# Turning the first tile's residual behind the soma gates in a recurrent gating kernel

### What is the reference?

```python
x = x + einsum('bnh,boh->bno', x, W[subject]) + b[subject]        # subject layer, the sum is y
ctx   = ema(y, tau_ctx)                                           # a scan over time
gated = y * sigmoid(einsum(concat[y, ctx], Wg) + bg)
mod   = 0.5 + sigmoid(gelu(y @ Wn1.T + bn1) @ Wn2.T + bn2)        # two rows
traces = [ema(gated * mod[d], tau[d]) for d in range(2)]          # two scans
temporal = sum(traces[d] * softmax(blend)[d])
gate = sigmoid(temporal @ Wtemp.T + btemp)
soma = gelu(y @ Wsoma.T + bsoma)
out  = (soma * gate) @ Wout.T
return y + layernorm(out) * gamma + beta
```

### What was edited?

For the first tile, ScalarE writes y + beta into `xraw` as it does for the later tiles, and the two turns stand behind the gates of the soma; the vector beta and GpSimd's additions go. The output weights land in other buffers. TensorE makes the first temporal layer with the high halves of the weights first and with their low halves last, and VectorE makes these low halves behind the last blended channel. Tile 2 is loaded after the second turn. In the third tile, the second subject's weight is split earlier on ScalarE and VectorE. One soma weight is split before the first y, and one split is moved behind the setting of the decays.

```diff
@@ sync
-            sp.wait_ge(xl, 2 * KT)
             for i in range(AT_OUT, END):
                 load_weight(i)
+            sp.wait_ge(w_lo, END)
             sp.dma_start(gamma_b[:], gamma.partition_broadcast(P)).then_inc(affine_in, 16)
-            sp.dma_start(beta_b[:], beta.partition_broadcast(P)).then_inc(affine_in, 16)
             residual(0)
-            sp.wait_ge(w_lo, END)
             load_x(2)
             spread_mod(1)
             store(0)
@@ tensor
+            def first_temporal_layer():
+
+                for k in range(KT):
+                    pe.wait_ge(w_hi, AT_TEMP + k + 1)
+                    pe.wait_ge(bl_lo, k + 1)
+                    for o in range(KT):
+                        if k == 0:
+                            pe.wait_ge(g_sum, o + 1)
+                        pe.matmul(psA[:, o], cols(wtemp, k, o)[HI], cts[:, tr_slot(k), HI], start=k == 0, stop=False)
+                        pe.matmul(psA[:, o], cols(wtemp, k, o)[HI], cts[:, tr_slot(k), LO], start=False, stop=False)
+                for k in range(KT):
+                    weights(AT_TEMP + k + 1)
+                    for o in range(KT):
+                        m = pe.matmul(psA[:, o], cols(wtemp, k, o)[LO], cts[:, tr_slot(k), HI],
+                                      start=False, stop=k == KT - 1)
+                        if k == KT - 1:
+                            m.then_inc(t_mm, 1)
@@ scalar
             def first_gates():
 
+                split_weight(AT_TEMP)
+                split_weight(AT_TEMP + 1)
+                gate(0, 0)
                 keep(0, 2)
-                gate(0, 0)
+                split_weight(AT_TEMP + 2)
+                split_weight(AT_TEMP + 3)
                 keep(0, 3)
+                act.wait_ge(y0_full, KT)
+                residual_with_beta(0)
+                gate(0, 1)
+                split_blend(0, 0)
                 split_out_weight(0)
                 split_out_weight(1)
-                gate(0, 1)
-                split_blend(0, 0)
+                gate(0, 2)
+                split_blend(0, 1)
                 split_out_weight(2)
                 split_out_weight(3)
-                gate(0, 2)
-                split_blend(0, 1)
                 gate(0, 3)
                 split_blend(0, 2)
...
                     soma_act(n + 1, 0)
+                    if boundary:
+                        second_weights_high()
                     soma_act(n + 1, 1)
-                if boundary:
-                    second_weights_high()
@@ gpsimd
-            add_beta(0)
@@ vector
             def traces(n, first=False, last=False):
...
-                    if first and c == 0:
-                        turn(n, 0, y)
-                    if c == 1 and not last:
-                        turn(n, 1, y if first else xraw)
+                    if c == 1 and not first and not last:
+                        turn(n, 1)
                 if not last:
                     y_low(n + 1, (0,))
                 blend_low(n, KT - 1)
+                if first:
+                    for i in range(AT_TEMP, AT_OUT + 2):
+                        split_weight(i)
                 if not last:
                     y_low(n + 1, (1, 2, 3))
...
                 context_lows(n + 1, (0, 1))
+                if first:
+                    dve.wait_ge(sg_lo, KT)
+                    turn(n, 0)
                 context_scans(n + 1, (2, 3))
+                if boundary:
+                    second_weights_low()
                 context_lows(n + 1, (2, 3))
+                if first:
+                    turn(n, 1)
...
             add_ctx(0, 0)
-            for i in range(AT_TEMP, AT_OUT):
-                split_weight(i)
             first_step()
```

More of the change, by code:

```diff
@@ L63, with build @@
 V_COLS = V_BN2 + 1
-def build(nc, x_t, ids, w_subj, b_subj, w_g, w_n1, w_soma, w_temp, w_out, vecs, gamma, beta, out):
+def build(nc, x_t, ids, w_subj, b_subj, w_g, w_n1, w_soma, w_temp, w_out, vecs, gamma, out):
     mod_dram = nc.dram_tensor("mod_rows", (D * N,), F32).ap()
@@ L108, in build @@
         gamma_b = sb("gamma_b", [P, E])
-        beta_b = sb("beta_b", [P, E])
+        spare = sb("spare", [P, E])
         vec = sb("vec", [P, V_COLS])
@@ L175, in build @@
         last_half, last_scaled, last_squared = (sem(f"last_{n}") for n in ("half", "scaled", "squared"))
-        turned, res_in, res_beta = sem("turned"), sem("res_in"), sem("res_beta")
+        turned, res_in = sem("turned"), sem("res_in")
         ln_squared, ln_scaled, ln_eps, ln_rstd, result = (
@@ L215, in staged @@
                 return stage[s], stage_in[s], 64 if s == 0 else 48
-            return xraw[:, i - AT_OUT], late_in[i - AT_OUT], 16
+            return [normed[:, 0], normed[:, 1], gamma_b[:], spare[:]][i - AT_OUT], late_in[i - AT_OUT], 16
         block = ctx.enter_context(nc.Block())
@@ L489, in first_gate_layer, with temporal_layer @@
                 odd_product(0, 3)
-            def temporal_layer(n, first=False):
+            def temporal_layer(n):
                 for k in range(KT):
-                    if first:
-                        weights(AT_TEMP + k + 1)
                     need(pe, bl_lo, n * KT + k + 1)
@@ L626, in step @@
                 subject_layer(n + 1, first)
-                temporal_layer(n, first)
+                if first:
+                    first_temporal_layer()
+                else:
+                    temporal_layer(n)
                 hidden(n + 1)
@@ L707, in full_y0, with make_y @@
                        .then_inc(y0_full, 1)
-            def make_y(n, b, first=False):
+            def make_y(n, b):
                 for o in range(KT):
@@ L713, in make_y @@
                 need(act, gated, n * KT)
-                if first:
-                    need(act, turned, n * KT)
                 for o in range(KT):
@@ L869, in last_gates, with temporal_gate @@
                 split_blend(n, 3)
-            def temporal_gate(n, i, last=False):
+            def temporal_gate(n, i, first=False, last=False):
                 need(act, t_mm, n * KT + i + 1)
@@ L876, in temporal_gate @@
                     need(act, result, n * KT)
+                elif first:
+                    act.wait_ge(w_lo, AT_OUT + 2)
                 else:
@@ L890, in second_weights_high, with finish_step @@
                     act.activation(wl0[:, k, HI], xraw[:, k], ACT.Copy).then_inc(w1_hi, 1)
-            def finish_step(n, boundary=False, before_last=False):
+            def finish_step(n, first=False, boundary=False, before_last=False):
                 for i in range(KT):
-                    temporal_gate(n, i)
+                    temporal_gate(n, i, first)
                 split_ctx(n + 1, (0,))
@@ L916, in first_step @@
                 first_gates()
-                make_y(1, 0, first=True)
+                make_y(1, 0)
                 split_blend(0, KT - 1)
-                finish_step(0)
+                finish_step(0, first=True)
             def step(n, b_next, boundary=False, before_last=False):
@@ L927, in step @@
                 gates(n, b_next)
-                finish_step(n, boundary, before_last)
+                finish_step(n, boundary=boundary, before_last=before_last)
             def last_step(n):
@@ L971, in _ @@
             split_weight(AT_N1)
-            for i in range(AT_SOMA, AT_SOMA + 2):
+            for i in range(AT_SOMA, AT_SOMA + 3):
                 split_weight(i)
@@ L975, in _ @@
             high_y0()
-            for i in range(AT_SOMA + 2, AT_SOMA + 4):
-                split_weight(i)
+            split_weight(AT_SOMA + 3)
             full_y0()
@@ L1019, in _ @@
         def _(pool):
[L1020 to L1025, removed]
             def inv_std(n, rows=KT):
@@ L1041, in _ @@
             pool.wait_ge(mh_done, 1)
-            pool.wait_ge(affine_in, 32)
-            add_beta(0)
             inv_std(0)
@@ L1195, in blend_low, with turn @@
                 minus(apart(cts[:, tr_slot(c), LO]), timed(tr0[:, c % 2]), apart(cts[:, tr_slot(c), HI])).then_inc(bl_lo, 1)
-            def turn(n, i, source=xraw, last=False):
+            def turn(n, i, last=False):
                 if last:
@@ L1206, in turn @@
                     parts = turning
-                if source is xraw and i == 0:
-                    need(dve, yb_done, n * KT)
+                if i == 0:
+                    need(dve, yb_done, (n + 1) * KT)
                 for j in range(PAIR):
-                    rows_j = source[:, :, j * HALF + i:(j + 1) * HALF:2]
+                    rows_j = xraw[:, :, j * HALF + i:(j + 1) * HALF:2]
                     dve.transpose(parts[:, :, j].rearrange("p b (k f) -> p b k f", k=KT),
@@ L1268, in gate_low, with gate_soma_and_scan @@
                 minus(xs_sgs[:, c, LO], gate_slots[c], xs_sgs[:, c, HI]).then_inc(sg_lo, 1)
-            def gate_soma_and_scan(n):
+            def gate_soma_and_scan(n, first=False, boundary=False):
                 context_scans(n + 1, (0,))
@@ L1305, in finish @@
```

(20 more changed lines are left out.)

### What does the profiler show before the change?

One profiled execution on the slowest core, in us unless ns is written; L12 is line 12 of the kernel. 1 busy time (PEld: TensorE's weight loads), 2 busy tenths in 40 slices (PEclk: granted clock), 3 DMA queues, 4 the chain that ended last, 5 costly groups with the idle time before them and its releaser, 6 DMA issues.

```text
span 539.4 us, 7941 instructions
## 1 busy us (share of the span) xinstructions
PE 521.9 (97%) x2834; PEld 452.9 (84%) x2834; DVE 458.3 (85%) x740; ACT 277.3 (51%) x521; POOL 35.8 (7%) x77
## 2 busy tenths in 40 slices
PE   8999689999999999999889999999999999999996
PEld 7898568898788988899668998889988898889875
DVE  6799999889967999649995899948997689989994
ACT  6868465641747346552374625654255632773252
POOL 0000003400002000110000100020000200002002
PEclk9999989999999999999999999999999999999998
DMA  7625302313003140061400404013120311005012
GB/s 246 241 80 158 70 9 78 119 41 86 33 0 117 40 117 0 11 186 41 117 1 0 142 17 117 1 70 86 32 85 0 118 41 40 0 2 156 2 39 80
DMA packets 32640, 37.93 MB, mean 70 GB/s; under 512 B 2770, under 2 KB 19666, under 8 KB 32610
## 3 DMA queue, kind: packets, MB, share of 16 engines
q1 hardware_dynamic: 32178, 37.14, 23.2%
q10 hardware_dynamic: 432, 0.41, 0.3%
HBM read 20.73 MB, written 8.42 MB: 54 GB/s over the span
## 4 chain that ended last, share of the span: by engine, by line
PE 58%; DVE 28%; ACT 6%; issue 3%; DMA 3%; POOL 1%; SPq 0%; DVEq 0%; POOLq 0%; ACTq 0%
PE psB L353 9%; PE psB L355 9%; PE psB L354 9%; DVE tr L1241 7%; PE psA L353 6%; PE psA L355 6%; PE psA L354 6%; PE psA L561 4%; PE psA L558 4%; PE psA L557 4%; DVE tr L1062 3%; DVE cts L1065 3%; DVE th L1062 3%; DVE tr L1169 2%; DMA xraw<-in_x_t 1%
## 5 line engine op out<-in xcount | busy, mean ns | idle before, releaser
L1241 DVE TENSOR_TENSOR_SCAN tr<-decay,tr_last,tr 128x512 f32<-128x512 f32 x64 | 78.5, 1269 | 0.0
L759 ACT ACTIVATE th<-th,half_b 128x512 f32<-128x512 f32 x32 | 23.1, 723 | 75.8 <-DVE th L1062 47.8
L353 PE MATMUL psA<-cts,wtemp 128*128 128x512 f32 x112 | 45.3, 404 | 9.9 <-DVE cts L1065 5.2
L1062 DVE SCALAR_TENSOR_TENSOR tr<-th,blend,mod 128x512 f32<-128x512 f32 x64 | 45.3, 749 | 1.3
L1065 DVE TENSOR_TENSOR cts<-tr,cts 128x512 fp32r<-128x512 f32 (+1 forms) x72 | 42.7, 594 | 4.2 <-ACT cts L736 2.0
L814 ACT ACTIVATE cts<-tr 128x512 fp32r<-128x512 f32 x32 | 21.5, 671 | 46.6 <-DVE tr L1250 46.6
L353 PE MATMUL psB<-xs_sgs,wl 128*128 128x512 f32 x116 | 45.2, 390 | 0.0
L354 PE MATMUL psB<-xs_sgs,wl 128*128 128x512 f32 x116 | 45.2, 390 | 0.0
L355 PE MATMUL psB<-xs_sgs,wl 128*128 128x512 f32 x116 | 45.1, 389 | 0.0
L354 PE MATMUL psA<-cts,wtemp 128*128 128x512 f32 x112 | 44.5, 397 | 0.0
L355 PE MATMUL psA<-cts,wtemp 128*128 128x512 f32 x112 | 44.3, 396 | 0.0
(11 more groups left out here) (243 smaller groups left out, 1449.4 us busy)
## 6 DMA issues: line engine op xcount, KB each, us to landing
out<-res SPq DMA_DIRECT2D x31, 256.0 KB, 2.2
xraw<-in_x_t SPq DMA_DIRECT2D x7, 1024.0 KB, 5.5
res<-normed SPq DMA_DIRECT2D x56, 128.0 KB, 2.7
mod<-mod_rows SPq DMA_DIRECT2D x8, 512.0 KB, 3.7
res<-in_w_g SPq DMA_DIRECT2D x4, 256.0 KB, 4.8
res<-in_w_temp SPq DMA_DIRECT2D x4, 256.0 KB, 3.4
xraw<-in_w_out SPq DMA_DIRECT2D x4, 256.0 KB, 3.3
xraw<-in_w_subj SPq DMA_DIRECT2D x1, 1024.0 KB, 5.5
```

The costliest lines, as they stand in the source:

```text
L353: pe.matmul(dst, w[HI], a[HI], start=start, stop=False)
L759: act.activation(th[:, o % 2], th[:, o % 2], ACT.Tanh, bias=half_b[:, V_BG + o:V_BG + o + 1], scale=0.5)\
L1062: return dve.scalar_tensor_tensor(out=dst, in0=a, scalar=s, in1=b, op0=op0, op1=op1)
L1241: dve.tensor_tensor_scan(buf, decay[:, 1 + d:2 + d].to_broadcast([P, N]), buf, tr_last[:, d, c:c + 1], ALU.mult, ALU.add).then_inc(trace, 1)
```

### How long did it take before?

| | |
|---|---|
| time, median of 3 runs (lowest, highest) | 541.02 us (540.62, 541.08) |
| profiled execution: its time, and its span | 541.45 us, 539.4 us |
| busy: TensorE, VectorE, ScalarE, GpSimd | 97%, 85%, 51%, 7% |
| chain that ended last: TensorE, VectorE, ScalarE | 58%, 28%, 6% |
| TensorE's waits from 44 to 100 us | 4.5 us once for VectorE's th (L1062), 1.8 us in two for its cts (L1065) |
| TensorE's waits from 100 us to the end | 3.4 us in two, at 268 and 273 us, for VectorE's cts (L1065) |
| granted TensorE clock from 65 to 70 us, from 70 to 75 us | 0.50, 0.81 of full speed; 1.00 from 75 to 520 us |
| GpSimd's additions of beta (L1025) | 89.97 to 97.04 us |

### What was predicted before the run?

VectorE's chain into the second tile was taken as the bound: 1.1 us later through tile 2's load, up to 2 us more through queued stores. Forecast 542.7 us, between 540.4 and 544.8; faster 0.2, same 0.24, slower 0.56.

### Did it help?

New time over old: 1.0029, so close to no change.

The changed kernel takes 542.87 us (median of 15 runs, 541.60 to 544.27) where the kernel before takes 541.02 us. The ratio is 1.0029, with a 95% interval from 1.0022 to 1.0036: slower by about 1.6 us by that ratio, and by 1.85 us between the medians.

A forecast was written before the change was run, and what follows sets the result against it.

The forecast's parts named there:

- The gain in the first tile counts only if the second tile keeps it, and there VectorE's chain sets the time: Second tile: last blended channel arrives at 142.4 us, TensorE starts on it at 142.45, so VectorE's chain sets the time.
- VectorE and TensorE reach the soma gates 2.5 us sooner: First tile: with two turns and four low halves moved behind, both engines reach the soma gates some 2.5 us sooner.
- Without GpSimd's additions of beta the context lows end about 1 us sooner: Next tile's context low halves on VectorE: about 1 us more gain without GpSimd, ending near 88.1 instead of 91.55 us.
- The second turn can't start before 95 us, because it overwrites what the first four copies still read, and ends near 97.1: VectorE's second turn: waits for four copies to land, starts no sooner than 95 us, ends near 97.1; load at 99.7.
- The load alone puts the chain back by 1.1 us, and the stores behind it by up to 2 us more: Tile 2's load lands at 105.2 us, last blended channel at 143.6, 1.1 us later; queued modulations and stores up to 2 more.
- The earlier split of the second subject's weight brings nothing: Boundary to the second sequence: no gain, since the load of tile 4 at 228.08 us follows the modulation.

### Why was the prediction right?

The prediction was 542.7 us, and 542.87 was measured. The main cause of the loss is that the late turns put copies into the chain that carries the second tile. Tile 2's load goes out at 99.2 us instead of 82.0, the row of modulations lands behind it, the four stores of tile 0 leave together behind that, the norm that feeds them waits for the residual copies, and VectorE's first turn in the second tile waits for the last store until 111.88 us instead of starting at 110.00. With the load cut to 64 KB, the rest of tile 2's input left out, and the norm freed of its wait for the residual copies, the otherwise same kernel took 539.39 us: 3.5 us less than the changed kernel and 1.7 us less than the kernel before. No run takes both waits away with the whole load in place.

- *The gain in the first tile counts only if the second tile keeps it, and there VectorE's chain sets the time.* Right. TensorE came to the third blended channel of the second tile some 1.8 us sooner than before, waited 1.87 us for it, and started on the last one at 144.31 us instead of 142.45.
- *VectorE and TensorE reach the soma gates 2.5 us sooner*, an estimate without a sum. Too little for VectorE: its first gate began at 79.42 instead of 83.07 us, and its context lows ended 4.5 us sooner, where 3.5 was forecast. TensorE ended its first temporal layer only about 1.6 us sooner; it was granted half clock (0.50) from 70 to 75 us, in the midst of that layer.
- *Without GpSimd's additions of beta the context lows end about 1 us sooner.* Right for these: one that took 1.45 us beside GpSimd took 0.42. The two scans behind them gained 2.05 us more, 2.42 instead of 4.47 us, which the prediction left out; the second turn's wait for the first copies, until 94.06 us, swallowed it. The Trainium skill's "GPSIMD Engine Reference" says, in its table of the engine's properties, that GpSimd shares its interfaces to the on-chip memory with VectorE, with contention where a VectorE instruction has two inputs there; the trace agrees for these.
- *The second turn can't start before 95 us, because it overwrites what the first four copies still read, and ends near 97.1.* Right: it waited until 94.06 and ended at 96.2, after which the load went out at 99.2, forecast 99.7.
- *The load alone puts the chain back by 1.1 us, and the stores behind it by up to 2 us more.* The sum is right and its parts are incomplete. Behind the load, ScalarE ended y + beta, which the turn reads, at 110.83 us instead of 109.89, 0.94 us later, and the last store landed 1.0 us after that, at 111.86. But this store did not stand in the queue: it was issued at 107.03, as soon as the norm was done, and took 4.8 us to land, where stores in the kernel before took 2.1 to 2.7. And the norm had waited until 101.3 us for the residual copies, a wait that the prediction did not name. With the load cut, the norm still waited for them until 101.1, and the turn started at 110.54, 0.5 us later than before the change. With the norm freed alone it started at 111.45, held by a store. Only without both did it start sooner than before, at 109.68. That the total fits to 0.2 us is partly luck: of its 1.7 us above the kernel before, 1.1 are the load's, some 0.6 are left for the stores, which no sum gives, and the norm's wait is not in it.
- *The earlier split of the second subject's weight brings nothing.* Right: alone it took 541.15 us, ratio 1.0005 with an interval that holds 1, and the load of tile 4 still went out 0.43 us behind the modulations.

Not settled: with the low halves made first and the turns still late, the kernel took 541.96 us, some 0.9 us less than the changed kernel, while its turn starts only 0.3 us sooner. The intervals overlap. TensorE's half clock may carry a part: an execution of the changed kernel showed a granted clock of 0.78 from 275 to 280 us, where 1.00 was granted with the low halves first. Of the 15 timed executions of the changed kernel, the five with a mean granted clock of 0.992 or more took 541.60 to 542.11 us, all above the 541.02 of the kernel before; the ten with less took 541.83 to 544.27. So up to some 1 us of the loss goes along with the clock. Whether the clock costs it, or a later turn brings both about, no run isolates.

### What carries over to other kernels?

Work moved out of one engine's critical list takes its copies with it: follow each buffer that it holds to the load that overwrites it, and each copy in a shared queue to what is issued behind it. A small copy that gates others is best not issued behind a large load; to issue it ahead, or to free the buffer so that the load goes early, is what this suggests, though no run here tried either. When two late waits lie side by side, taking away one shows only a part (1.05 us with the load cut, 0.73 with the norm freed, 3.48 with both); take both away before ruling either out.

### What did the runs show of the hardware?

A 4 KB copy issued 0.65 us behind a 1 MB load in the same queue landed 4.6 us after its issue, against 1.2 us alone and 1.5 us behind a load of 64 KB. The Trainium skill's "DMA: Bandwidth & Descriptors", section "Queues, rings and completion order", says that a copy's semaphore increment, by which a waiting engine learns that the copy is done, lands only after every earlier write of the same DMA engine; the three numbers agree.

The granted clock of TensorE (1.00 is 2.4 GHz) fell to its lower level, 1.2 GHz, behind a short wait in some executions and not in others. Windows of the changed kernel (us, then busy time and count of TensorE, granted clock, DMA share, GB/s):

```profile
138.00:140.00 2.00, 0.31 (x1) 1.00 0.00 0
140.00:142.00 2.00, 2.00 (x8) 0.72 0.00 0
142.00:144.00 2.00, 2.00 (x6) 0.50 0.00 0
144.00:146.00 2.00, 1.88 (x8) 0.93 0.04 8
```

The wait before was 1.87 us. In the kernel before, waits of 1.88 and 1.54 us at the boundary left the clock at 1.00, and with the low halves made first so did waits of 2.06 and 1.53 us at this place of the second tile. So the length of one wait does not decide it; what does is open. Here the slow stretch was over when the last channel came, so in this execution it cost little.
